# Value matmuls of two key groups back to back, and row maxima carried by small transfers into a copied query stack

**Profile.** How to read it: one execution, slowest core, us unless ns; L and a number is a source line. 1 busy time by engine, 2 the same in 40 slices (tenths; PEclk the granted TensorE clock), 3 DMA queues, 4 the chain that set the end, 5 groups by cost and what they waited for, 6 DMA issues and landing times.

```text
span 1276.9 us, 26197 instructions
## 1 busy us (share of the span) xinstructions
PE 1078.3 (84%) x6722; PEld 757.6 (59%) x6748; DVE 706.6 (55%) x1607; ACT 786.4 (62%) x1838; POOL 493.4 (39%) x915
## 2 busy tenths in 40 slices
PE   3658799999999999999988999999356737999990
PEld 3524455555555555555535888888334536888880
DVE  7766566776666676677644444434488911111114
ACT  3426677877888787787764555555465504656553
POOL 4048773333333323333241333333314772333333
PEclk9879999999999999999989999999767977999995
DMA  9921100000000000000033111111530112211116
GB/s 201 171 47 43 34 32 1 2 0 0 0 0 0 0 0 0 0 0 0 2 132 86 46 45 43 45 44 36 171 115 27 49 51 60 54 49 45 52 33 197
DMA packets 70862, 61.04 MB, mean 48 GB/s; under 512 B 7980, under 2 KB 61264, under 8 KB 70803
## 3 DMA queue, kind: packets, MB, share of 16 engines
q1 hardware_dynamic: 61494, 43.06, 14.6%
q0 software_dynamic: 8640, 16.93, 4.1%
q10 hardware_dynamic: 672, 0.36, 0.1%
HBM read 31.83 MB, written 29.41 MB: 48 GB/s over the span
## 4 chain that ended last, share of the span: by engine, by line
PE 67%; POOL 10%; issue 6%; ACT 5%; SPq 4%; DVE 4%; DMA 3%; ACTq 0%; POOLq 0%
PE psum L1341 11%; PE psum L1225 10%; PE psum L1322 10%; PE psum L1282 10%; POOL sorted_rows L1464 8%; PE psum L1211 5%; PE psum L1133 5%; PE psum L1135 4%; PE psum L1134 4%; PE psum L1305 3%; ACT pT L1040 2%; ACT kz L1008 2%; SPq L434 2%; PE psum L1285 2%; SPq L427 2%
## 5 line engine op out<-in xcount | busy, mean ns | idle before, releaser
L729 DVE TENSOR_REDUCE mpart<-psum 128x4 f32<-128x512 f32 x576 | 364.1, 686 | 176.4 <-PE psum L1285 98.3
L1040 ACT ACTIVATE pT<-psum 128x512 f32<-128x512 f32 (+3 forms) x768 | 338.6, 499 | 130.0 <-PE psum L1341 123.0
L1341 PE MATMUL psum<-qm,kz 128*128 128x512 f32 (+2 forms) x768 | 289.4, 406 | 9.7 <-ACT pT L1040 8.6
L1541 POOL TENSOR_SCALAR_AFFINE_SELECT pT<-pT 128x128 f32<-128x128 f32 x512 | 150.3, 304 | 336.3 <-ACT pT L1040 330.8
L1282 PE MATMUL psum<-kz,qs 128*128 128x512 f32 x576 | 236.2, 426 | 15.0 <-ACT qs L1011 11.8
L1488 POOL DMA_INDIRECT expert_rows<-yo,destf x142 | 137.8, 970 | 281.8 <-ACT yo L939 171.3
L1341 PEld LDWEIGHTS psum<-qm,kz 128*128 128x128 f32 x768 | 140.4, 191 | 75.9 <-ACT pT L1040 58.1
L1322 PE MATMUL psum<-pT,Vs 128*32 128x512 f32 (+3 forms) x1536 | 164.4, 500 | 14.6 <-POOL pT L1541 14.5
L1282 PEld LDWEIGHTS psum<-kz,qs 128*128 128x128 f32 x576 | 107.9, 190 | 111.2 <-DVE mpart L729 79.6
L634 DVE TENSOR_TENSOR gl<-psum,gh 128x128 fp32r<-128x128 f32 x142 | 41.4, 292 | 229.0 <-ACT gh L914 229.0
L1464 POOL DMA_INDIRECT sorted_rows<-rows,slot_i x128 | 129.6, 1012 | 74.9 <-issue 36.2
(11 more groups left out here) (213 smaller groups left out, 1653.6 us busy)
## 6 DMA issues: line engine op xcount, KB each, us to landing
sorted_rows<-pad_rows SPq DMA_DIRECT2D x2, 4615.0 KB, 42.2
xg<-sorted_rows SPq DMA_DIRECT2D x142, 65.0 KB, 1.8
yback<-expert_rows SPq DMA_DIRECT2D x16, 512.0 KB, 7.4
wst<-in_W SPq DMA_DIRECT2D x4, 1024.0 KB, 6.3
expert_rows<-yo,destf POOLq DMA_INDIRECT x142, 2.2
xres<-in_x SPq DMA_DIRECT2D x4, 512.0 KB, 8.7
sorted_rows<-rows,slot_i POOLq DMA_INDIRECT x128, 2.3
vraw<-in_w SPq DMA_DIRECT2D x1, 2048.0 KB, 11.7
```

The source lines that it names most:

```text
L729: nc.vector.reduce_max(mpart[:, :, i, jt], psum[:, bank, :].rearrange("p (j k) -> p j k", j=HPG), AX).then_inc(sem("ring_vec"), 1)
L1040: nc.scalar.activation(pT[:, (g % 4) * HPG + j, 0:width], psum[:, bank, skip:skip + width], ACT.Exp, scale=HD ** -0.5).then_inc(sem("exp_d ...
L1341: nc.tensor.matmul(psum[:, 4 + (NB * n + u) % SCORES, 0:width + skip], kz[n % 2][:, j, jt * P:(jt + 1) * P], qm[n % 2][:, q0 - skip:q0 + w ...
L1541: nc.gpsimd.affine_select(out=blk, in_=blk, compare_op=ALU.is_ge, fill=0.0, base=0, pattern=[[1, P]], channel_multiplier=-1).then_inc(sem( ...
```

**Starting point.**

| what | value |
|---|---|
| time, median of three (lowest to highest) | 1278.61 us (1278.09 to 1279.27) |
| span of the profiled execution | 1276.9 us |
| TensorE matmul busy | 1078.3 us (84%) |
| TensorE weight load busy | 757.6 us (59%) |
| ScalarE busy | 786.4 us (62%) |
| VectorE busy | 706.6 us (55%) |
| GpSimd busy | 493.4 us (39%) |
| share of the chain that ended last | TensorE 67%, GpSimd 10%, issue 6%, ScalarE 5%, VectorE 4%, DMA 3% |

**Computes.**

```python
q = split_heads(lora_linear(x, wq, aq, bq))   # (4, 16, 1024, 8)
k = split_heads(lora_linear(x, wk, ak, bk))
v = split_heads(lora_linear(x, wv, av, bv))
scores = jnp.einsum('bhqd,bhkd->bhqk', q, k) / jnp.sqrt(jnp.float32(HEAD_DIM))
causal = jnp.tril(jnp.ones((S, S), dtype=bool))
scores = jnp.where(causal, scores, -jnp.inf)
attn = jax.nn.softmax(scores, axis=-1)
ctx = jnp.einsum('bhqk,bhkd->bhqd', attn, v)
...
x = x + attention(xn) + top2_mixture(xn)      # then the second layer
```

**Modification.**

- `pv` is emitted for two groups one after the other, at every second group boundary, and the last two of an iteration after the fourth score matmul of the next one (before: one group at each boundary, the last after the second score matmul).
- The maxima are no longer written into the token-major queries `tq`. VectorE writes minus the maxima in two parts into a tile `mt` (64 columns used); each `m` unit is one transpose of `mt` (before: four of `tq`), and ScalarE copies 64 partitions of 128 values of it into `mrow`. GpSimd no longer clears the two columns in `tq`.
- The stack `qm` is filled from `qs` by one DMA of 512 KB, issued from the sync engine at the start of an iteration for the next one. Then, for each of the two halves, eight DMAs of 2 KB (four rows of 128 values) put the rows of `mrow` at partitions 24 and 25 of each head's 32. Score matmuls of a half wait for its eight DMAs, those of the first half at the start of the iteration.
- The unit `o` of the half that ends an iteration, and ScalarE's two copies of the outputs, come some scores later.
- The sync engine runs this loop between the start and the loads of the mixture's weights, which waited for the last `m` unit before.

```diff
--- before.py
+++ after.py
@@ -134,7 +134,7 @@
         rnn_bh = keep("rnn_bh", [RC])
         destf = keep("destf", [OUTS], I32)
         negm = keep("negm", [HPG, TPB])
-        negh = keep("negh", [HPG, TPB], F32R)
+        mt = keep("mt", [P])
         mall = keep("mall", [HPG, TPB])
         mpart = keep("mpart", [HPG, TPB, TPB])
         recip = keep("recip", [2, TPC, HPG])
@@ -149,6 +149,7 @@
         Vn = at("Vn", Z + 65536, [NIT, TPB, HPG * HD])
         qs = [at(f"qs{i}", Z + 81920 + 4096 * i, [SEQ], F32R) for i in range(2)]
         qm = [at(f"qm{i}", Z + 90112 + 4096 * i, [SEQ], F32R) for i in range(2)]
+        mrow = at("mrow", Z + 159744, [P], F32R)
         tq = [at(f"tq{i}", Z + 98304 + 4096 * i, [TPB * HPG, 32]) for i in range(2)]
         tk = [at(f"tk{i}", Z + 106496 + 4096 * i, [TPB * HPG, 32]) for i in range(2)]
         Vs = [at(f"Vs{i}", Z + 114688 + 4096 * i, [TPB, HPG, 32]) for i in range(2)]
@@ -286,7 +287,7 @@
                     given += 1
                 if u == 6 and nxt:
                     units.append((u, ("k", 1)))
-                if u == 7 and n >= 1:
+                if u == 10 and n >= 1:
                     units.append((u, ("o", 1)))
                 if u == 27 and n >= 0:
                     units.append((u, ("o", 0)))
@@ -369,6 +370,9 @@
             for n in (NIT - 2, NIT - 1):
                 body(n, None)
 
+        def jt_first(u):
+            return u % HPG == 0 and GROUPED[u // HPG][1] == 0
+
         def wait(eng, name, count, per, turn):
 
             if turn is None:
@@ -437,7 +441,30 @@
             sp.wait_ge(sem("bias_rows_out"), 32)
             sp.dma_start(bz[0:3, :], bias_rows).then_inc(sem("bz_in"), 16)
 
-            sp.wait_ge(sem("ring_full"), all_upto(NIT - 2, ("m", 1)))
+            def wait_alone(name, count, per, turn):
+
+                wait(sp, name, count, per, turn)
+                if turn is not None:
+                    sp.sem_inc(sem("sync_waited"), 1)
+
+            def body(n, turn):
+                m = n + 1
+                if m >= NIT:
+                    return
+                wait_alone("ring_sca", upto(n - 1, ("q", 1)) if n >= 0 else len(FRONT), PER_SCA, turn)
+                if n >= 1:
+                    wait_alone("b_full", NB * n, NB, turn)
+                sp.dma_start(qm[m % 2][:].bitcast(F32), qs[m % 2][:].bitcast(F32)).then_inc(sem("q_copied"), 16)
+                wait_alone("q_copied", 16 * (m + 1), 16, turn)
+                for half in range(2):
+                    wait_alone("ring_sca", upto(n, ("m", half)), PER_SCA, turn)
+                    for part, t in [(part, t) for part in range(2) for t in range(TPC)]:
+                        lanes = ((2 * half + part) * TPC + t) * HPG
+                        q0 = (half * TPC + t) * P
+                        sp.dma_start(qm[m % 2][3 * HD + part::32, q0:q0 + P].bitcast(F32),
+                                     mrow[lanes:lanes + HPG, :].bitcast(F32)).then_inc(sem(f"m_rows{half}"), 16)
+
+            attention_iterations(sp, body)
             for n in range(4):
                 src = (W1, W3)[n // 2].rearrange("e d f -> d e f")[:, 4 * (n % 2):4 * (n % 2) + 4, :]
                 if n >= 2:
@@ -714,6 +741,7 @@
             router_vector(v, 0, done)
 
             v.wait_ge(sem("maxima_empty"), 1)
+            v.wait_ge(sem("mt_zeroed"), 1)
 
             def body(n, turn):
                 cn = Count(n, turn)
@@ -734,15 +762,14 @@
                             (weights_hi_lo if w[1] == 1 else weights_hi)()
                 if n + 1 < NIT:
 
-                    par = (n + 1) % 2
                     wait(v, "ring_vec", cn.vec, PER_VEC, turn)
                     step_a(v, nc.vector.tensor_reduce(mall[:], mpart[:], AX, ALU.max), n, turn, 1)
                     step_a(v, nc.vector.tensor_scalar(negm[:], mall[:], -1.0, None, ALU.mult), n, turn, 2)
-                    step_a(v, nc.vector.tensor_copy(negh[:], negm[:]), n, turn, 3)
-                    cols = tq[par][:].rearrange("p (t j) r -> p j t r", j=HPG)
-                    nc.vector.tensor_copy(cols[:, :, :, 24], negh[:].bitcast(F32))
-                    nc.vector.tensor_tensor(cols[:, :, :, 25], negm[:], negh[:].bitcast(F32),
-                                            ALU.subtract).then_inc(sem("m_ready"), 1)
+                    parts = mt[:, 0:2 * HPG * TPB].rearrange("p (h k t j) -> p k j h t", h=2, k=2, j=HPG)
+                    whole = negm[:].rearrange("p j (h t) -> p j h t", h=2)
+                    step_a(v, nc.vector.tensor_copy(parts[:, 0].bitcast(F32R), whole), n, turn, 3)
+                    nc.vector.tensor_tensor(parts[:, 1], whole, parts[:, 0], ALU.subtract).then_inc(
+                        sem("m_ready"), 1)
 
             def mixture0_part(t, n):
                 return t[:, 4 * FF * (n % 2):4 * FF * (n % 2 + 1)]
@@ -1008,11 +1035,14 @@
                         last = nc.scalar.activation(kz[m % 2][:, j, r], psum[:, bank, :], ACT.Copy,
                                                     scale=cst[:, C_HEAD + j:C_HEAD + j + 1])
                 elif kind == "q":
+                    if n >= 0:
+                        wait(a, "q_copied", 16 * (n + 1), 16, turn)
                     last = nc.scalar.copy(qs[n % 2][:, r], psum[:, bank, :])
                 else:
-                    if n >= 1:
-                        wait(a, "b_full", NB * n, NB, turn)
-                    last = nc.scalar.copy(qm[(n + 1) % 2][:, r], psum[:, bank, :])
+                    if n >= 0:
+                        wait(a, f"m_rows{half}", 128 * (n + 1), 128, turn)
+                    lanes = slice(half * 2 * HPG * TPC, (half + 1) * 2 * HPG * TPC)
+                    last = nc.scalar.copy(mrow[lanes, :], psum[lanes, bank, 0:P])
                 last.then_inc(sem("ring_sca"), 1)
 
             a.wait_ge(sem("stacks_zeroed"), 1)
@@ -1039,9 +1069,9 @@
                         bank = 4 + (NB * n + u) % SCORES
                         nc.scalar.activation(pT[:, (g % 4) * HPG + j, 0:width], psum[:, bank, skip:skip + width],
                                              ACT.Exp, scale=HD ** -0.5).then_inc(sem("exp_done"), 1)
-                    if u == 3 and n >= 1:
+                    if u == 6 and n >= 1:
                         take_outputs(n - 1, turn, 1)
-                    if u == 20 and n >= 0:
+                    if u == 22 and n >= 0:
                         take_outputs(n, turn, 0)
                     if u == 12 and n + 2 < NIT:
 
@@ -1299,7 +1329,7 @@
                     src = tq[n % 2][:].rearrange("p x r -> p (x r)")
                 else:
                     wait(pe, "m_ready", n + 2, 1, turn)
-                    src = tq[(n + 1) % 2][:].rearrange("p x r -> p (x r)")
+                    return nc.tensor.transpose(psum[:, bank, 0:P], mt[:], ident)
                 for t in range(TPC):
                     c0 = (half * TPC + t) * P
                     last = nc.tensor.transpose(psum[:, bank, t * P:(t + 1) * P], src[:, c0:c0 + P], ident)
@@ -1332,8 +1362,8 @@
                 for u in range(NB):
                     if n >= 0:
                         g, j = divmod(u, HPG)
-                        if u == 0:
-                            wait(pe, "ring_sca", upto(n - 1, ("m", 1)), PER_SCA, turn)
+                        if jt_first(u):
+                            wait(pe, f"m_rows{GROUPED[g][0]}", 128 * (n + 1), 128, turn)
                         if not (n == 0 and u < SCORES):
                             wait(pe, "exp_done", NB * n + u + 1 - SCORES, NB, turn)
                         jt = GROUPED[g][1]
@@ -1342,9 +1372,11 @@
                                          kz[n % 2][:, j, jt * P:(jt + 1) * P],
                                          qm[n % 2][:, q0 - skip:q0 + width],
                                          start=True, stop=True).then_inc(sem("b_full"), 1)
-                    if u == 1 and n >= 1:
+                    if u == 3 and n >= 1:
+                        pv(n - 1, turn, NGROUPED - 2)
                         pv(n - 1, turn, NGROUPED - 1)
-                    if n >= 0 and u % HPG == HPG - 1 and u > HPG:
+                    if n >= 0 and u % (2 * HPG) == HPG - 1 and u > HPG:
+                        pv(n, turn, u // HPG - 2)
                         pv(n, turn, u // HPG - 1)
                     for w in fills.get(u, ()):
                         ring_fill_signal(n, turn, w, cn)
@@ -1358,6 +1390,7 @@
             for _, w in FRONT:
                 ring_fill_signal(-2, None, w, cf)
             attention_iterations(pe, body)
+            pv(NIT - 1, None, NGROUPED - 2)
             pv(NIT - 1, None, NGROUPED - 1)
             ce = Count(NIT, None)
             for _, w in BACK:
@@ -1513,7 +1546,6 @@
                 q, k = tq[par], tk[par]
                 nc.gpsimd.tensor_tensor(q[:, :, 8:16], heads(n, turn, 0), q[:, :, 0:8], ALU.subtract)
                 nc.gpsimd.tensor_copy(q[:, :, 16:24], q[:, :, 0:8])
-                nc.gpsimd.memset(q[:, :, 24:26], 0.0)
```

(1 more changed line is left out.)

**After the run.** Change in run time: +8.7%.

The changed kernel takes 1390.68 us (median of four, 1383.27 to 1397.62) beside 1278.35 us of the kernel before on the same chip: ratio 1.0873, 95% interval 1.0827 to 1.0918, which is 112 us slower. It lies outside the range that was forecast, on the other side.

The account below looks back on a forecast made before the run. TensorE was taken to set the pace, except in an iteration's tail. Pairing takes 21 us off, later starts and the moved value group put 13 on: 8 us faster, 1270 us, between 1247 and 1289.

Parts of the forecast that it names:

- the price of the issues: Between the maxima's copy and the next iteration's first score: issuing eight transfers one after another was allowed 0.8 us.
- landing: After the eight transfers are issued, ahead of the first score: they were to land 1.8 us later, about 433.9.
- 0.2 us later than before: At an iteration's start: first score 0.2 us late; with a value group of about 0.6 us, 0.8 us lost per iteration.
- the strongest way to the other side: At 15 boundaries: eight small transfers take 2 us more than allowed, TensorE and ScalarE idle, about 1292 us; slower had chance 0.3.
- The gain of pairing: Value groups in attention: two back to back pay the 0.22 us fixed part once; six pairs save 1.3 us per iteration, 21 in all.
- set the pace: In the attention iterations: TensorE, 98.7 us busy in 100 at full clock, sets the pace except in an iteration's tail.
- the shorter copy: ScalarE's copy of the maxima, started at 430.97 before the change, would end near 431.3.
- The copy of the whole stack: The query stack's copy runs on an idle queue, an iteration ahead, and costs nothing.
- six transposes less: In the tail: two transposes instead of eight take 0.9 us off TensorE, but where it isn't what ends last.

**Why the prediction was wrong.**

**The main cause.** The change puts eight transfers of 2 KB, issued one after another by the sync engine, between ScalarE's copy of the row maxima and the first score matmul of the next iteration. Each issue holds that queue for 497 ns, so the eighth starts 3.9 us behind the copy and the first score 1.7 us behind that, and TensorE is idle for about 2.7 us at the end of almost every attention iteration (2.0 or less at the first two of 15 boundaries). Behind that idle stretch its granted clock is at half at 12 of the 15 boundaries (in one of them 0.50 over the next 3.7 us), and that costs at least as much again as the wait. With the eight merged into two transfers of four times the size, and the maxima laid out in the order that this needs, the ratio to the time of before fell from 1.087 to 1.028. A smaller part is the pairing of the value groups: alone, with the maxima carried the old way, it made the ratio 1.026; the transfers without the pairing made it 1.061.

**The account of a steady iteration.** It grew from 35.6 to 43.6 us. Of these 8.0 us, 2.3 belong to the pairing (with pairs alone an iteration at full clock takes 37.9 us). Another 2.3 are the longer gap between the last score and the next iteration's first (3.1 instead of 0.8 us; with the wait filled by other matmuls an iteration at full clock takes 40.2 us, 2.3 more than 37.9). The last 3.4 (43.6 less 40.2) are matmuls at half clock, of which 2.7 go when the wait at the boundary is filled (43.6 to 40.9); the rest lies behind a second wait, ahead of the eleventh score. Times fifteen, 8.0 us are 120 us, and the first and the last iterations lose less; measured are 112.

**The step that failed first: the price of the issues.** I allowed 0.8 us for issuing eight transfers one after another, a figure without a row, plus 1.8 us for landing, and so put the first score of an iteration 2.6 us behind the copy of the maxima and 0.2 us later than before. The issue of the eighth transfer starts 3.9 us behind the copy (16 transfers take 8.77 us), and the first score 1.7 us behind that issue: 5.6 us in all. Counted from the last step of the maxima it comes 2.7 us later than before (6.9 us instead of 4.2). The landing was sized well; the issues were not. The kernel with two transfers in place of eight shows that it was the number: 3.1 us from the copy to the first score, and the transfers no longer release the score. The Trainium skill, in SBUF — State Buffer, section The DMA setup-cost knee, puts the setup part of a transfer at about 50 ns plus a few hundred, whatever its size. The trace agrees with that in the time for which one issue holds the queue: 497 ns for 2 KB, 526 for 8 KB, 516 for 512 KB. Eight such setups one behind the other make a few us and not 0.8, an estimate from that page's figure.

**The step that was missing: the clock.** The kernel before runs its attention at a granted clock of 1.00, and I priced a wait as a wait. I had even named eight transfers that take 2 us more than allowed as the strongest way to the other side, but at 1292 us, as idle time of 15 iterations. That sum doesn't come out either: 2 us at 15 boundaries are 30 us, which on the forecast of 1270 make 1300, above the stated range. The issues did take more by 3.1 us (3.9 instead of 0.8), and the slower clock behind them was left out. Nine matmuls without a use, put into the wait, brought the ratio from 1.087 to 1.055 (1342.49 us): they make no transfer faster, and half-clock time falls from 8.2 to 1.6 us per iteration. The Trainium skill, in TensorE: Matmul & The Clock Gate, section HAM oscillation — how this bites in real kernels, describes this pattern: a wait for DMA in each step of a loop lets the clock fall again each time, and every step starts at the lower rate. The trace agrees with the pattern, though not at every step: behind waits of 1.9 to 2.8 us the clock was at 0.50 at 12 of 15 boundaries and at 1.00 behind the other three.

**The gain of pairing.** I took the fixed part of a value group, 0.22 us out of durations, as saved once per pair: 1.3 us per iteration, 21 us in all. Two groups 512 wide take 1.92 us as a pair, and one takes 1.06, so a pair saves 0.2 in duration. But in the kernel before, the next matmul already starts 0.99 us behind the start of a single group (425.03 to 426.02), and in the changed one 1.86 us behind the start of a pair (425.49 to 427.35):

```profile
425.03 1.06 PE L1322 MATMUL psum<-pT,Vs 128*32 128x512 f32 x8
426.02 0.50 PE L1282 MATMUL psum<-kz,qs 128*128 128x512 f32 x1
```

```profile
425.49 1.92 PE L1352 MATMUL psum<-pT,Vs 128*32 128x512 f32 x16
427.35 0.50 PE L1312 MATMUL psum<-kz,qs 128*128 128x512 f32 x1
```

So only some 0.13 us per pair is gained in the order of TensorE, 0.8 us per iteration if all six gain as much, because the start and the end of a group already overlapped with its neighbours. The kernel with three pairs and single groups behind them fits that, but doesn't show it by itself: 35.1 us per iteration beside 35.6, 0.5 for three pairs and the later key unit together. Durations of overlapped instructions don't add up; starts do.

**What pairing cost, and I had not seen.** With pairs and the maxima carried the old way the kernel was 2.6% slower. Value matmuls are also what TensorE does while ScalarE is busy with something else. The output copy (0.58 us) was moved next to four key copies (2.44 us), and the value groups that had filled that time stand behind it now. TensorE waited 2.2 us ahead of the eleventh score of an iteration. Moving the key unit (the transposes whose results those copies read) four scores later, beside a pair, brought the ratio from 1.026 to 1.003. Pairs in the tail cost more than the rest: the exponentials there are short, two of them last 0.67 us beside a pair of 1.71, and ScalarE stands idle 1.2 us. With pairs only for the first six of the twelve groups and the later key unit the kernel took 1269.03 us, ratio 0.993 (0.9908 to 0.9953), and an iteration 35.1 us instead of 36.1. Whether those three pairs gain anything, or the later key unit alone, was not measured.

**What held.** TensorE did set the pace in the kernel before, and the shorter copy took 0.26 us as I had put it (0.3). The copy of the whole stack by DMA lands in 2.9 us, early in the iteration. That it costs nothing, and that six transposes less gain nothing in the tail, is shown only as a sum: the kernel with two transfers in place of eight and the one with pairs and the maxima carried the old way lie within each other's intervals (1.0278, 1.0223 to 1.0333, beside 1.0262, 1.0228 to 1.0296), and their iterations at full clock take 37.7 and 37.9 us. So of the 0.9 us of transposes 0.2 at most is left after what the transfers cost.

**What stays open.** No kernel was run with single value groups and two transfers, so what the row route is worth beside the old schedule isn't measured. Nor was a kernel run with the wait ahead of the eleventh score filled, so its part of the half clock is only what the other left. Why the same wait of 2.2 us is followed by half clock in all of 14 iterations of the changed kernel, and in only 3 of 14 with pairs and the maxima carried the old way, stays open. That the transfers were slow to issue was shown by their number; from which engine they are issued was not varied.

**What to carry to other kernels.**

Count transfers, not bytes, on a path that something waits for: here each issue from one queue costs 0.5 us in series, so merge them before you shorten what they carry. Where TensorE runs at full clock, price a new idle stretch at its length plus the matmuls at half rate behind it: here the wait added 2.3 us per iteration and filling it gave 2.7 back. It is a risk and not a fixed price: a wait of 2.2 us elsewhere in the loop cost almost no clock when it was the only one. Before you gather TensorE's filler work into larger pieces, look at what the other engines do at the place it leaves: the gain is the overlap of starts, 0.13 us here, and one uncovered copy chain costs 2.2 us.

**What the hardware showed that was not expected.**

One issue from the sync engine takes the same time over a factor of 256 in size (497 ns for 2 KB, 516 ns for 512 KB). An idle stretch of 1.9 to 2.8 us ahead of an iteration's first score was followed by half clock at 12 of 15 boundaries; with 2.12 us of matmuls without a use in that stretch, and 0.9 us of idle at most left, it was so at none of 15. Filling that stretch also brought the clock back at another place: the wait of 2.2 us ahead of the eleventh score, untouched by it, was followed by half clock in 6 of 14 iterations instead of 14 of 14.
